# The attention layer of a four-layer graph network: the product with the values issued in two pieces a batch, another order of issue on four engines, and bias rows stored once per column

### Which function is being tuned?

```python
h = jnp.maximum(_layernorm(x, axis=-1), 0.0)
q, k, v = proj(Wq, bq), proj(Wk, bk), proj(Wv, bv)       # [B, 4, 512, 32]
attn = jnp.einsum('bhnd,bhmd->bhnm', q, k) * scale
attn = jnp.where(adj[:, None, :, :] == 0, NEG, attn)
attn = jax.nn.softmax(attn, axis=-1)
out = jnp.einsum('bhnm,bhmd->bhnd', attn, v)
out = out.transpose(0, 2, 1, 3).reshape(Bx, Nx, C) @ Wo.T + bo
x = x + (out - mu) * jax.lax.rsqrt(var + EPS) * gamma + beta
...  # three more graph layers on x
```

### What was edited?

`weigh` issues its 32 matmuls of a half batch at once. The lists of TensorE, VectorE, ScalarE and GpSimd in layer 0 get another order: TensorE issues several scores of the next node tile before transposes of the present one, and the transposes of the last unit of a batch come before the first scores of the next; VectorE makes the mask of the next batch at the end of its step and the first norm's moments later in it; GpSimd does the first norm before the scaling of the second. bv, bo, gamma, beta and the bias of the third layer are stored as 128 columns and read four times by a broadcast view, where before they were stored as 512 columns each. The loads of weights come directly after the first x; ident_bf, bias2, the third x and the rows come later, and x has three semaphores in place of two. TensorE begins layer 0 once the q weights are scaled, before the vectors of later layers are made. The third layer gets waits that belong to the later loads, and a few that repeat one already there; the order of steps is written with BATCH in place of numbers.

```diff
+def over_tiles(row):
+
+    return row.unsqueeze(1).broadcast_to([P, TILES, DIM])
+
+
+def by_tile(rows):
+
+    return rows.rearrange("p (t d) -> p t d", d=DIM)
...
-    rows = k.sb("rows", [P, 4 * ROW])
-    bv, bo, gamma, beta = (rows[:, i * ROW:(i + 1) * ROW] for i in range(4))
+    rows = k.sb("rows", [P, 4 * DIM])
+    bv, bo, gamma, beta = (over_tiles(rows[:, i * DIM:(i + 1) * DIM]) for i in range(4))
...
+        def load_x(b):
+            sp.dma_start(x_rows(X, b).rearrange("p (t c) -> p t c", c=DIM),
+                         dram["x"][b.n:b.n + 1, :, :].rearrange("b (t p) c -> p (b t) c", p=P)
+                         ).then_inc(x_got[b.n % 3], 16)
+
         def step(found):
             b0, b1 = found[0], found[1]
-            if b0:
-                sp.dma_start(x_rows(X, b0).rearrange("p (t c) -> p t c", c=DIM),
-                             dram["x"][b0.n:b0.n + 1, :, :].rearrange("b (t p) c -> p (b t) c", p=P)
-                             ).then_inc(x_got[b0.par], 16)
-                if b0.n == 0:
-                    sp.dma_start(rows[:], dram["rows"]).then_inc(rows_got, 16)
+            if b0 and b0.n != 2:
+                load_x(b0)
             if not b1:
                 return
+            if b1.n == 0:
+                load_x(Batch(2))
+                sp.dma_start(rows[:], dram["rows"]).then_inc(rows_got, 16)
...
     def on_pool(pool):
+        def load_adj(b):
+            if b.n >= 2:
+                pool.wait_ge(s["masked"], b.n - 1)
+            pool.dma_start(adj[:, b.par, :].rearrange("p (t m) -> p t m", m=NODES),
+                           dram["adj"][b.n:b.n + 1, :, :].rearrange("b (t p) m -> p (b t) m", p=P)
+                           ).then_inc(adj_got[b.par], 16)
+
         def step(found):
             b0, _, _, b3, b4 = found
             if b3:
                 if b4.n == 0:
                     pool.wait_ge(rows_got, 16)
                 post.on_pool(nc, pool, b4, s["yn_ready"], b4.n)
+            if b0:
+                if b0.n == 0:
+                    load_adj(b0)
+            if b0:
+                norm.on_pool(nc, pool, b0, s["h_ready"], b0.n)
+            if b0:
+                if b0.n >= 1:
+                    pool.wait_ge(s["hT_psum"], b0.n)
+                norm.apply_on_pool(nc, pool, h, x_tiles(X, b0), b0).then_inc(s["h_ready"], 1)
+            if b0 and b0.n >= 1:
+                load_adj(b0)
+            if b4:
                 if b4.n >= 1:
                     pool.wait_ge(s["yg_ready"], b4.n)
                 post.apply_on_pool(nc, pool, yn, lambda t: y[:, t * DIM:(t + 1) * DIM], b4
                                    ).then_inc(s["yn_ready"], 1)
             if b4:
                 pool.wait_ge(s["yn_ready"], b4.n + 1)
-                nc.gpsimd.tensor_tensor(yg[:], yn[:], gamma, ALU.mult).then_inc(s["yg_ready"], 1)
+                nc.gpsimd.tensor_tensor(by_tile(yg[:]), by_tile(yn[:]), gamma, ALU.mult).then_inc(s["yg_ready"], 1)
+            if b4:
                 pool.wait_ge(s["yg_ready"], b4.n + 1)
-                nc.gpsimd.tensor_tensor(yb[:], yg[:], beta, ALU.add).then_inc(s["yb_ready"], 1)
-            if b0:
-                if b0.n >= 2:
-                    pool.wait_ge(s["masked"], b0.n - 1)
-                pool.dma_start(adj[:, b0.par, :].rearrange("p (t m) -> p t m", m=NODES),
-                               dram["adj"][b0.n:b0.n + 1, :, :].rearrange("b (t p) m -> p (b t) m", p=P)
-                               ).then_inc(adj_got[b0.par], 16)
-                norm.on_pool(nc, pool, b0, s["h_ready"], b0.n)
-                if b0.n >= 1:
-                    pool.wait_ge(s["hT_psum"], b0.n)
-                norm.apply_on_pool(nc, pool, h, x_tiles(X, b0), b0).then_inc(s["h_ready"], 1)
+                nc.gpsimd.tensor_tensor(by_tile(yb[:]), by_tile(yg[:]), beta, ALU.add).then_inc(s["yb_ready"], 1)
...
-            nc.vector.tensor_tensor(V[:, b.par, :], psW[:], bv, ALU.add).then_inc(s["v_ready"], 1)
+            nc.vector.tensor_tensor(by_tile(V[:, b.par, :]), by_tile(psW[:]), bv, ALU.add).then_inc(s["v_ready"], 1)
...
 
         def step(found):
             b0, b1, b2, b3 = found
-            if b0:
-                dve.wait_ge(x_got[b0.par], 16 * (b0.pair + 1))
-                norm.moments_of(nc, dve, x_tiles(X, b0), b0)
             masked_scores(b2, 0, 0)
             masked_scores(b2, 0, 1)
+            masked_scores(b2, 0, 2)
+            masked_scores(b2, 0, 3)
+            masked_scores(b2, 1, 0)
+            evacuate(b2, 0, 1)
+            if b0:
+                dve.wait_ge(x_got[b0.n % 3], 16 * (b0.n // 3 + 1))
+                norm.moments_of(nc, dve, x_tiles(X, b0), b0)
+            if b3 and b3.n < BATCH - 1:
+                reciprocals(b3)
+            masked_scores(b2, 1, 1)
+            if b1:
+                low_half(b1, "q", qhi, qlo, w["bqs"][:, 0:1])
+            masked_scores(b2, 1, 2)
             if b0:
                 norm.aggregates(nc, dve, b0)
-            masked_scores(b2, 0, 2)
-            if b3 and b3.n < BATCH - 1:
-                reciprocals(b3)
-            masked_scores(b2, 0, 3)
-            evacuate(b2, 0, 1)
-
-            masked_scores(b2, 1, 0)
-            if b1:
-                low_half(b1, "q", qhi, qlo, w["bqs"][:, 0:1])
-            masked_scores(b2, 1, 1)
-            masked_scores(b2, 1, 2)
+            masked_scores(b2, 1, 3)
+            masked_scores(b2, 2, 0)
+            evacuate(b2, 1, 1)
+            masked_scores(b2, 2, 1)
+            if b1:
+                low_half(b1, "k", khi, klo, w["bk"][:, 0:1])
+            masked_scores(b2, 2, 2)
+            masked_scores(b2, 2, 3)
+            masked_scores(b2, 3, 0)
             if b3:
                 divided(b3)
-            masked_scores(b2, 1, 3)
-            evacuate(b2, 1, 1)
-
-            masked_scores(b2, 2, 0)
-            if b1:
-                low_half(b1, "k", khi, klo, w["bk"][:, 0:1])
-            masked_scores(b2, 2, 1)
-            if b1:
-                mask(b1)
-            masked_scores(b2, 2, 2)
+            masked_scores(b2, 3, 1)
+            evacuate(b2, 2, 1)
             if b1:
                 values(b1)
-            masked_scores(b2, 2, 3)
-            evacuate(b2, 2, 1)
-
-            masked_scores(b2, 3, 0)
-            masked_scores(b2, 3, 1)
+            masked_scores(b2, 3, 2)
             if b3:
                 outputs(b3)
-            masked_scores(b2, 3, 2)
             if b3:
                 dve.wait_ge(s["y_ready"], b3.n + 1)
                 post.moments_of(nc, dve, lambda t: y[:, t * DIM:(t + 1) * DIM], b3)
             masked_scores(b2, 3, 3)
+            if b1:
+                mask(b1)
             evacuate(b2, 3, 1)
+            if b2 and b2.n == BATCH - 1:
+                reciprocals(b2)
             if b3:
                 post.aggregates(nc, dve, b3)
-            if b2 and b2.n == BATCH - 1:
-                reciprocals(b2)
...
             evacuate(b3, 3, 2)
+            evacuate(b3, 3, 3)
             exponentials(b2, 0, 0)
+            exponentials(b2, 0, 1)
             if b1:
                 rectify(b1)
-            evacuate(b3, 3, 3)
-            exponentials(b2, 0, 1)
+            exponentials(b2, 0, 2)
             evacuate(b2, 0, 0)
-            exponentials(b2, 0, 2)
             exponentials(b2, 0, 3)
+            exponentials(b2, 1, 0)
             if b1:
                 high_half(b1, "q", qhi, w["bqs"][:, 0:1])
-
             evacuate(b2, 0, 2)
-            exponentials(b2, 1, 0)
+            exponentials(b2, 1, 1)
             evacuate(b2, 0, 3)
-            exponentials(b2, 1, 1)
-            evacuate(b2, 1, 0)
+            exponentials(b2, 1, 2)
             if b3:
                 shares(b3)
-            exponentials(b2, 1, 2)
+            evacuate(b2, 1, 0)
+            if b1:
+                high_half(b1, "k", khi, w["bk"][:, 0:1])
             exponentials(b2, 1, 3)
-
+            exponentials(b2, 2, 0)
+            exponentials(b2, 2, 1)
             evacuate(b2, 1, 2)
-            if b1:
-                high_half(b1, "k", khi, w["bk"][:, 0:1])
-            exponentials(b2, 2, 0)
             evacuate(b2, 1, 3)
-            exponentials(b2, 2, 1)
-            evacuate(b2, 2, 0)
             exponentials(b2, 2, 2)
             exponentials(b2, 2, 3)
-
+            evacuate(b2, 2, 0)
+            exponentials(b2, 3, 0)
+            exponentials(b2, 3, 1)
             evacuate(b2, 2, 2)
-            exponentials(b2, 3, 0)
             evacuate(b2, 2, 3)
-            exponentials(b2, 3, 1)
+            exponentials(b2, 3, 2)
             evacuate(b2, 3, 0)
-            exponentials(b2, 3, 2)
             exponentials(b2, 3, 3)
...
-        def weigh(b, half, tiles):
+        def weigh(b, half):
             if not b:
                 return
-            if tiles[0] == 0:
-                g = 4 * b.n + 2 * half + 1
-                pe.wait_ge(s["v_ready"], b.n + 1)
-                pe.wait_ge(s["probT_act"], 3 * g + ON_ACT[3])
```

(152 more changed lines are left out.)

### What did one profiled run look like?

One profiled execution on the slowest core, in us unless ns is written; L12 is line 12 of the kernel. 1 busy time (PEld: TensorE's weight loads), 2 busy tenths in 40 slices (PEclk: granted clock), 3 DMA queues, 4 the chain that ended last, 5 costly groups with the idle time before them and its releaser, 6 DMA issues. The chain is left out here.

```text
span 1062.9 us, 20697 instructions
## 1 busy us (share of the span) xinstructions
PE 880.7 (83%) x6118; PEld 676.5 (64%) x6148; DVE 790.6 (74%) x2348; ACT 772.1 (73%) x1685; POOL 652.0 (61%) x1012
## 2 busy tenths in 40 slices
PE   3688888888888888569997687989989899859887
PEld 1466556565555665348776566767767677648776
DVE  2578877878788877558786359888888897867884
ACT  1588888888888887569998447666666665378995
POOL 3114455555554424988996656776767767357994
PEclk9999999999999999779999899999999999979999
DMA  7876666677777741233443111211212111000112
GB/s 166 114 100 91 90 91 90 98 100 100 98 104 105 101 67 21 41 52 49 62 60 60 20 21 21 39 21 22 41 21 40 21 21 22 1 0 21 41 41 60
DMA packets 56894, 61.98 MB, mean 58 GB/s; under 512 B 3024, under 2 KB 43984, under 8 KB 56656
## 3 DMA queue, kind: packets, MB, share of 16 engines
q1 hardware_dynamic: 31440, 35.50, 21.5%
q0 software_dynamic: 25344, 25.17, 16.7%
HBM read 56.46 MB, written 4.19 MB: 57 GB/s over the span
## 5 line engine op out<-in xcount | busy, mean ns | idle before, releaser
L415 ACT ACTIVATE att_prob<-att_score,att_low 128x512 f32<-128x512 f32 x256 | 184.0, 720 | 67.3 <-DVE att_low L293 67.3
L507 PE MATMUL att_psT<-all_kept,att_prob 128*128 128x128 f32 x1024 | 162.8, 282 | 38.5 <-ACT att_prob L415 38.5
L507 PEld LDWEIGHTS att_psT<-all_kept,att_prob 128*128 128x128 f32 x1024 | 115.5, 141 | 104.3 <-ACT att_prob L415 81.6
L293 DVE CUSTOM_DVE_ANT_0 att_score<-att_psS,att_away 128x512 f32<-128x512 f32 x256 | 168.7, 676 | 0.4 <-issue 0.4
L1119 DVE COPY_PREDICATED kinds_chosen<-kinds_is_kind,kinds_psS 128x256 f32<-128x256 uint16 x384 | 135.2, 438 | 43.8 <-PE kinds_psS L1259 38.5
L492 PE MATMUL att_psS<-att_ks,att_qs 96*128 96x512 f32 x256 | 114.1, 476 | 14.3 <-DMA att_ks<-att_klo 8.1
L1257 PE MATMUL kinds_psS<-kinds_hhi,kinds_ahi 128*128 128x512 f32 x256 | 116.3, 454 | 2.5 <-DVE kinds_not_first L1152 1.7
L252 POOL TENSOR_SCALAR att_spread<-att_rtotal 128x512 f32<-128x512 f32 x16 | 10.0, 627 | 175.6 <-DVE att_rtotal L315 175.5
L424 ACT ACTIVATE att_probT<-att_psT 128x512 f32<-128x512 f32 x192 | 112.9, 588 | 4.1 <-PE att_psT L507 2.1
L1259 PE MATMUL kinds_psS<-kinds_hhi,kinds_alo 128*128 128x512 f32 x256 | 101.1, 395 | 0.0
L1258 PE MATMUL kinds_psS<-kinds_hlo,kinds_ahi 128*128 128x512 f32 x256 | 100.6, 393 | 0.0
(11 more groups left out here) (135 smaller groups left out, 2215.5 us busy)
## 6 DMA issues: line engine op xcount, KB each, us to landing
all_adj<-in_adj POOLq DMA_DIRECT2D x48, 512.0 KB, 5.7
att_qs<-att_qhi SPq DMA_DIRECT2D x32, 256.0 KB, 5.3
att_ks<-att_khi SPq DMA_DIRECT2D x32, 256.0 KB, 6.4
all_x<-in_x SPq DMA_DIRECT2D x16, 256.0 KB, 8.0
att_qs<-att_qlo SPq DMA_DIRECT2D x16, 256.0 KB, 6.8
att_ks<-att_klo SPq DMA_DIRECT2D x16, 256.0 KB, 8.0
out<-all_x SPq DMA_DIRECT2D x16, 256.0 KB, 2.3
att_rows<-in_rows SPq DMA_DIRECT2D x1, 1024.0 KB, 5.8
```

What stands on the lines that cost most here:

```text
L293: nc.vector.tensor_tensor_reduce(score[:, hd, :], psS[:, hd, :], away[:, b.par, nt * NODES:(nt + 1) * NODES], 1.0, FAR, ALU.add, ALU.min, ...
L415: nc.scalar.activation(prob[:, g % 2, hd, :], score[:, hd, :], ACT.Exp, bias=low[:, g % 2, hd:hd + 1], scale=-1.0, accum_out=total[:, b.pa ...
L507: last = nc.tensor.transpose(psT[:, hd % 2, mt, :], prob[:, g % 2, hd, mt * P:(mt + 1) * P], c["ident"])
```

### How fast was the old version?

| | |
|---|---|
| time, median of 3 runs | 1064.58 us (1063.57 to 1065.47) |
| the profiled execution's own time | 1064.67 us |
| its span | 1062.9 us |
| TensorE busy | 880.7 us (83%) |
| VectorE busy | 790.6 us (74%) |
| ScalarE busy | 772.1 us (73%) |
| GpSimd busy | 652.0 us (61%) |
| mean granted TensorE clock | 0.966 of full speed |

### What was expected?

The prediction took a ring of waits, with no engine full, to bound the attention layer. From 1064.6 us it took 16 us for the batches and 5.5 us for the start: about 1043 us, 8 times in 10 between 1024 and 1057.

### Did it help?

Change in run time: -3.3%.

| | before | after |
|---|---|---|
| time, median of 4 runs | 1064.51 us | 1029.16 us (1027.22 to 1030.31) |
| ratio to before, 95% interval | | 0.9666 (0.9649 to 0.9683) |
| span of the profiled execution | 1062.9 us | 1027.3 us |
| TensorE busy | 880.7 us (83%) | 870.9 us (85%) |
| VectorE busy | 790.6 us (74%) | 777.0 us (76%) |

A forecast was written before the change was run, and what follows sets the result against it.

The forecast's parts named there:

- the term of the start: Start of layer 0: with weights loaded first and later layers' vectors later, h sets the start; 5.5 us saved.
- the term of the batches: Attention layer's batches: the new order saves 1.1 us in each of 15 full steps, 16 us.
- The two walks through the new order by hand: Attention batch of about 24.8 us: close to 23 us with durations of the rows, 24 with slightly longer hand-overs.
- Two pieces fewer: TensorE's product with the values: about 0.56 us a piece, so two pieces fewer take away at most 1.1 us a batch.
- Scores ahead: Attention layer: VectorE and ScalarE run on through the transposes, taking back part of ScalarE's 3.8 us wait a batch.
- The border as a loss: Each batch's border: TensorE, behind mask and copy, leaves VectorE and ScalarE dry; 2 us lost on 15 steps, 1072 us; slower 0.12.
- The broadcast views: Vectors read by broadcast views: they should cost nothing.
- the ring: Attention layer: no engine is full; a ring of waits among the engines bounds it.

### Why the prediction held, and which of its reasons did not

The forecast was 1043 us, faster by 21.5 us, in a range of 1024 to 1057 us; measured were 1029.16 us, 35.4 us faster. The direction and the term of the start were right; the term of the batches was mis-sized, and of the reasons behind it one rested on a row misread, one was void, one had the wrong sign and one was not seen. That the time fell into the range is in part luck.

**Main cause.** The gain arises in the attention layer alone: its first masked score starts 5.9 us earlier, and its 16 batches then take 356.8 us instead of 386.9. Those 30.1 us come with the new order of the engines' lists, in which they wait less for one another: in 200 us ScalarE waits 5.6 us for scores instead of 30.4, and TensorE's matmuls no longer wait the 20.1 us for exponentials. Single parts were put back alone in the new kernel. With the last transposes of a batch behind the next batch's first scores it took 1039.31 us, 10.2 us more; with VectorE's mask and first moments at their old places 1039.58 us, 10.4 us more; with the product in four pieces again, cut so that no piece waits longer for its inputs, 1035.74 us, 6.6 us more. So the border, the two places in VectorE's list and the two-piece product each carry a part, the product the smallest. The parts do not simply add up: with the whole old list of TensorE the new kernel took 1082.83 us, 53.7 us more, of which up to 15 us are by estimate a lower clock. What the new orders of ScalarE and GpSimd give by themselves was not tried.

**The start, 5.5 us: right.** The prediction said that weights waited behind bias loads and vectors of later layers, and that h, the first input after its norm, would set the start once they did not. The transposes of h began at 9.11 us instead of 14.55, 5.4 us earlier, 0.3 us after h was there.

**The batches, 1.1 us in each of 15 steps: mis-sized.** They gave 30.1 us, 2.0 us a step. The two walks through the new order by hand, between which that term lay, gave 23 and 24 us a batch, and the trace shows 22.5 between 120 and 320 us, less than both.

**Two pieces fewer, at most 1.1 us a batch: a row misread.** Each piece of the product is a switch of TensorE from 128x128 transposes to the product's 32-column tiles and back. The prediction put a piece at 0.56 us, from 8.5 us of idle weight loads going in and 9.3 us coming out, in 200 us. The second row is not the way out: of its four entries a batch (0.41, 0.24, 0.29 and 0.21 us) only the first follows the product, and the other three ways out are listed with ScalarE as what ended them. In the timeline of the old kernel:

```profile
197.18 0.59 PEld L523 LDWEIGHTS att_psO<-att_probT,att_v 128*32 128x32 f32 x16 [0.25 <-issue]
198.18 0.42 PEld L507 LDWEIGHTS att_psT<-all_kept,att_prob 128*128 128x128 f32 x4 [0.41 <-issue]
...
202.00 0.59 PEld L523 LDWEIGHTS att_psO<-att_probT,att_v 128*32 128x32 f32 x16 [0.17 <-issue]
203.00 0.42 PEld L507 LDWEIGHTS att_psT<-all_kept,att_prob 128*128 128x128 f32 x4 [0.41 <-ACT att_prob L415]
```

The way out shows 0.41 us behind all 32 pieces of those 200 us, whatever is named, and the way in 0.17 to 0.41, on average 0.27. That is 0.68 us a piece and a bound of 1.4 us a batch. The Trainium skill, TensorEngine Tiling (Array Packing), Key Properties, says that a change of tiling mode drains TensorE; these rows agree with that. The saving end to end is smaller, about 0.4 us a batch: the 6.6 us of the four pieces put back, 0.2 us a piece. In the old order the merged product alone gained nothing: 1067.37 against 1065.16 us. The weight loads' idle time around it fell by 11.8 us in 200, and TensorE's wait for exponentials rose by 8.0, as the next thing in its list was not ready any earlier. An idle time on the rows of a busy engine is worth what the other engines let through.

**Scores ahead: wrong.** The prediction counted on them to take back part of the 3.8 us a batch that ScalarE waited for scores. That wait did fall to 0.6 us; but with the scores alone put back between the transposes the kernel took 1026.39 us, and the wait stayed at 0.6. VectorE had its scores in time in the old kernel too, where none of its waits in that stretch was for a score; its waits stood at other items of its list (copies, oT, the halves of q and k). Even with the whole old list of TensorE ScalarE waited only 1.2 us a batch for scores, so most of the fall goes with the lists of the other engines; which item of them brought it was not isolated.

**The border as a loss: wrong sign.** The prediction named the last transposes ahead of the next scores as a bubble, as they wait for a copy that VectorE makes after the mask, and as the way to a slower kernel. They do wait for that copy (in one batch it ends at 209.19 us and they start at 209.31), but the next scores behind them wait for longer, for a transfer of k that takes up to 10.0 us from issue to landing (there it lands at 210.2 us), and start as it lands; the transposes fill that wait. Behind the scores they keep ScalarE 1.98 us from its next work, and 10.2 us are lost.

**Not seen: the mask.** It took 1.68 us in the old kernel and 0.69 in the new one, though nothing of it was changed: in the old one GpSimd's add to x had started 0.14 us before it. With the add put behind the mask in the old kernel the mask took 0.69 us and the kernel 5.9 us less (1059.13 us, ratio 0.9941, interval 0.9921 to 0.9962). Its new place in VectorE's list alone does not make it short: back at its old place in the new kernel it took 0.70 us, as GpSimd's list has a new order too. What it is worth in the new kernel stays open, as no run there made it long again; in the old kernel with the merged product it fell to 1.08 us and the time did not. The prediction did not ask why the mask was so long.

**The broadcast views: right.** The add of bv took 682 ns against 680, the product with gamma 1281 against 1286.

### What carries over to other kernels?

When no engine is full, an engine's idle time is no gain in waiting: merge or shorten only what the next engine in the ring waits for, and look first at what stands in an in-order list ahead of the work that others need. Put work whose inputs are there in front of work that waits for a transfer, and put work that waits for a load away from the head of a step. Where one instruction takes two lengths in one trace, look at what GpSimd began just before it. And before taking a row of waits for the price of one thing, look up its entries in the timeline: the row misread here had just as many entries as were expected.

### What did the runs show of the hardware?

VectorE's mask (bf16, SBUF to SBUF, 128x2048) and GpSimd's operations on SBUF did not share time but took turns. With GpSimd's add 0.13 us ahead the mask took 1.70 us, 1.15 us until the add's end and 0.55 us after it; with the add about 0.7 us ahead it took 1.08 us, again 0.55 us beyond the add's end. With the mask 0.23 us ahead the mask kept 0.69 us and the add took 1.59 us instead of 1.27. Each time the second one was done 0.14 us earlier than if it had waited out the first and then taken its whole time alone. When the two began within 0.02 us of each other the mask kept 0.70 us and GpSimd's four operations took 2.24 us instead of 1.74, although GpSimd's start is listed 0.01 us earlier. VectorE's score operations, which read PSUM, kept 0.68 us in both kernels. The Trainium skill, SBUF — State Buffer, section "SBUF: two separate sides", calls the port pair that the two engines share an exclusive lock, held for a whole instruction by whichever starts first, where VectorE's operation is in a two-port mode or has two SBUF inputs. The trace agrees with it in both directions, to within those 0.14 us; no run shows which mode the mask is in.

An engine that waits for a transfer can be listed as waiting for "issue": with the last transposes behind them, the first scores of a batch stood up to 1.0 us that way, until a transfer issued 10.0 us before had landed. And a wait can be listed with an engine that does not set its length: in the old kernel TensorE's way out of the product's tiles was 0.41 us each time, three times in four under ScalarE's name.
